# State space tail: the second half's factor products in four column groups of TensorE

### What is the reference?

```python
dtA = dt[:, None] * A
dC = C * (jnp.exp(dtA) - 1.0) / A
powers = jnp.exp(dtA[:, :, None] * jnp.arange(L))
K = 2.0 * jnp.einsum('dn,dnl->dl', dC, powers).real      # 512 channels x 512 steps
Kf = jnp.fft.rfft(K, n=2 * L, axis=-1)
```

### What was edited?

In the second half, product d goes to column group d mod 4: its output lies on partitions 32 (d mod 4) and up, at the same place in the bank as before. A group of products is copied out by two engines at once: ScalarE takes the partitions of column groups 0 and 1, VectorE those of 2 and 3, each with eight copies of 32 partitions x 64 elements in place of ScalarE's four of 32 x 256. TensorE waits for both engines before it reuses a pair of banks and before the spectrum. The first half is as it was, and so is the number of matmuls.

```diff
-                take_k(g)
+                take_k_half(g)
...
+            def take_k_half(g):
+
+                act.wait_ge(k_done, g + 1)
+                for e in range(2):
+                    for c in range(4):
+                        ins = act.copy(K[SR * c:SR * (c + 1), :, g * DG:(g + 1) * DG].rearrange("p i (b q e) -> p e i b q", b=2, e=4)[:, e, :, :, :],
+                                       ps[SR * e:SR * (e + 1), 2 * (g % 2):2 * (g % 2) + 2, :].rearrange("p b (q e i c) -> p e c i b q", e=4, i=4, c=4)[:, e, c, :, :, :])
+                ins.then_inc(k_out, 1)
...
@@ VectorE, between the two take_spectrum
+            for g in range(4, NDG):
+
+                dve.wait_ge(k_done, g + 1)
+                for e in range(2, 4):
+                    for c in range(4):
+                        ins = dve.tensor_copy(K[SR * c:SR * (c + 1), :, g * DG:(g + 1) * DG].rearrange("p i (b q e) -> p e i b q", b=2, e=4)[:, e, :, :, :],
+                                              ps[SR * e:SR * (e + 1), 2 * (g % 2):2 * (g % 2) + 2, :].rearrange("p b (q e i c) -> p e c i b q", e=4, i=4, c=4)[:, e, c, :, :, :])
+                ins.then_inc(k_out_high, 1)
...
@@ TensorE
+                    if g >= 6:
+                        pe.wait_ge(k_out_high, g - 5)
...
-                        ins = pe.matmul(ps[0:SR, 2 * u + d // 32, (d % 32) * SL:(d % 32 + 1) * SL],
-                                        right[h][:, :, e], left[h][:, :, e], start=True, stop=True)
+                        rows = slice(SR * (d % 4), SR * (d % 4 + 1)) if h else slice(0, SR)
+                        ins = pe.matmul(ps[rows, 2 * u + d // 32, (d % 32) * SL:(d % 32 + 1) * SL],
+                                        right[h][:, :, e], left[h][:, :, e], start=True, stop=True, skip_group_check=True)
...
                 pe.wait_ge(k_out, HD // DG * (h + 1))
+                if h:
+                    pe.wait_ge(k_out_high, HD // DG)
```

More of the change, by code:

```diff
@@ L1076, in state_space_spectrum @@
         k_out = ph.sem("k_out")
+        k_out_high = ph.sem("k_out_high")
         spec_done = ph.sem("spec_done")
```

### What did one profiled run look like?

The page is one execution under the profiler, slowest core; times in us unless marked ns, Lnnn a source line. Parts: engine busy times, 40 slices in busy tenths (PEclk is TensorE's granted clock), DMA queues, the critical chain, the costliest instruction groups (busy, mean ns, idle before and its releaser), DMA issues. The chain is left out here.

```text
span 3790.3 us, 67869 instructions
## 1 busy us (share of the span) xinstructions
PE 3195.7 (84%) x24192; PEld 1792.5 (47%) x24192; DVE 2408.1 (64%) x3732; ACT 1821.2 (48%) x2451; POOL 280.1 (7%) x172
## 2 busy tenths in 40 slices
PE   3878999999999999999973487787789769889998
PEld 1563665656565656565641233333343334444343
DVE  7936878787879797978744767777724132521222
ACT  5515767676767676867632266566510102400111
POOL 1200000000000000000000024433410000000000
PEclk8668999999999999999986777877899889989999
DMA  4533213130404040403102043433460220068998
GB/s 142 169 122 109 85 56 105 40 121 25 135 7 153 4 149 8 144 17 125 36 25 103 3 139 102 159 109 101 145 239 0 103 103 0 1 228 315 402 402 327
DMA packets 148241, 451.01 MB, mean 119 GB/s; under 512 B 16940, under 2 KB 37932, under 8 KB 146676
## 3 DMA queue, kind: packets, MB, share of 16 engines
q1 hardware_dynamic: 145908, 444.53, 33.4%
q0 software_dynamic: 2176, 4.33, 0.4%
HBM read 408.83 MB, written 20.05 MB: 113 GB/s over the span
## 5 line engine op out<-in xcount | busy, mean ns | idle before, releaser
L705 DVE TENSOR_TENSOR xh_prob_low<-xh_prob 128x1024 bf16<-128x1024 f32 x512 | 625.7, 1226 | 177.9 <-ACT xh_prob L599 177.9
L599 ACT ACTIVATE xh_prob<-xh_ps 128x1024 f32<-128x1024 f32 x512 | 523.0, 1024 | 272.7 <-PE xh_ps L505 260.8
L502 PE MATMUL xh_ps<-xh_v_parts,xh_prob 128*128 (+1 forms) x4096 | 422.0, 220 | 0.3 <-DVE xh_prob_low L705 0.3
L505 PE MATMUL xh_ps<-xh_v_parts,xh_prob_low 128*128 (+1 forms) x4096 | 409.0, 192 | 0.0
L490 PE MATMUL xh_ps<-xh_q_high,xh_k_parts 128*128 128x512 bf16 x1024 | 389.2, 380 | 14.4 <-ACT xh_q_low_max L592 10.3
L502 PEld LDWEIGHTS xh_ps<-xh_v_parts,xh_prob 128*128 128x128 bf16 x4096 | 367.9, 97 | 57.9 <-DVE xh_prob_low L705 0.4
L505 PEld LDWEIGHTS xh_ps<-xh_v_parts,xh_prob_low 128*128 128x128 bf16 x4096 | 362.1, 98 | 57.4
L492 PE MATMUL xh_ps<-xh_q_low_max,xh_k_high_one 128*128 128x512 bf16 x1024 | 389.0, 380 | 0.0
L574 ACT CAST xh_prob<-xh_ps 128x1024 bf16<-128x1024 f32 x384 | 375.8, 1014 | 27.0 <-PE xh_ps L481 22.1
L444 PE MATMUL xh_ps<-xh_ctx,x_wk 128*128 128x512 bf16 x1152 | 277.4, 387 | 38.5 <-DVE xh_k_parts L651 27.6
L459 PEld LDWEIGHTS xh_ps<-x_wv,xh_ctx 128*128 128x128 bf16 x4608 | 267.8, 100 | 53.9 <-issue 53.9
(11 more groups left out here) (456 smaller groups left out, 4305.7 us busy)
## 6 DMA issues: line engine op xcount, KB each, us to landing
xh_ctx<-ctx_parts SPq DMA_DIRECT2D x132, 768.0 KB, 4.3
tk_ctx<-ctxN SPq DMA_DIRECT2D x80, 768.0 KB, 4.4
moe_wg<-E_rg SPq DMA_DIRECT2D x24, 2048.0 KB, 22.5
moe_wu<-E_ru SPq DMA_DIRECT2D x24, 2048.0 KB, 19.1
moe_wd<-E_rd SPq DMA_DIRECT2D x24, 2048.0 KB, 21.7
tk_keys<-topk_keys SPq DMA_DIRECT2D x132, 132.0 KB
xh_k_high_one<-xh_k_parts SPq DMA_DIRECT2D x256, 64.0 KB, 2.0
ssm_context<-ctxT SPq DMA_DIRECT2D x16, 768.0 KB, 5.6
```

Of the source, the lines that this page charges most:

```text
L502: pe.matmul(ps[:, b, at:at + 2 * XE + 1], phigh[u][:, h, t * P:(t + 1) * P], vv[:, gt, h, 0:2 * XE + 1], start=(first and at == 0), stop=F ...
L505: ins = pe.matmul(ps[:, b, at + XE:at + 2 * XE + 1], plow[u][:, h, t * P:(t + 1) * P], vv[:, gt, h, XE:2 * XE + 1], start=False, stop=last ...
L599: act.activation(prob[u][:, :, :], ps[:, 2 + 2 * (u % 2):4 + 2 * (u % 2), :], ACT.Exp, scale=XSCALE).then_inc(p_ready, 1)
L705: dve.tensor_tensor(plow[u][:, :, :], prob[u][:, :, :], phigh[u], ALU.subtract).then_inc(p_low, 1)
```

### How long did it take before?

| | us |
|---|---|
| measured, median of 3 | 3790.24 (3785.69 to 3790.45) |
| profiled execution / its span | 3792.06 / 3790.3 |
| TensorE, VectorE, ScalarE, GpSimd busy over the span | 3195.7, 2408.1, 1821.2, 280.1 |
| line 1364, TensorE busy, both halves (1024 records) | 67.8 |
| 214 to 244 us: TensorE, VectorE, ScalarE busy | 29.12, 0.00, 5.29 |
| granted TensorE clock, 128.5 to 129.5 us (start of the first half's products) | 1.00 |
| granted TensorE clock, 130 to 136 us and 209.5 to 244 us | 0.50 |
| first half's first two groups, 256 records from 128.47 us | 16.94 |

### Did it help?

Change in run time: -0.38%.

| | before | after |
|---|---|---|
| measured, median of 10 runs each, us | 3791.1 | 3775.58 |
| ratio | | 0.9962 (95% interval 0.9952 to 0.9972) |
| profiled execution / its span, us | 3792.06 / 3790.3 | 3776.0 / 3774.2 |

A forecast was written before the change was run, and what follows sets the result against it. The prediction took TensorE, running alone for 51.7 us in the second half's products and spectrum, to bound the kernel there: 3790.2 - 15.8 (products) + 0.2 (last copy) = 3774.6 us, range 3763 to 3793.

The forecast's parts named there:

- the main mechanism: Second half's products: with four column groups in turn, the next load goes on beside the matmul of another group.
- Two terms of the sum: Second half's stretch: 15.8 us saved on the products, and about 0.2 us added by the last copy.
- the fp32 weight load or its hand-over to the matmul within one column group: Second half's products before the change: claimed to space records at 65.8 ns, after ruling out clock and issue.
- The size of the saving: Second half's products: 512 records at 35 ns, 17.9 us in place of 33.70, saving 15.8 us.
- the densest bf16 pairs of the trace: The gather's load and matmul pairs, 34.6 ns apart; the prediction took 35 ns from them as the new spacing.
- this step: Second half's copies: 1.7 us hidden within each 4.5 us group; only the last adds about 0.2 us to 1.48.
- The sum: Whole kernel: 3790.2 - 15.8 + 0.2 = 3774.6 us.

### Why was the prediction right, and where it missed?

The prediction was 3774.6 us (3763 to 3793), and 3775.58 was measured. The direction and the main mechanism held: consecutive products in different column groups overlap. Two terms of the sum were off, in opposite directions.

- **The main cause.** The 256 products of the second half ran alone on TensorE in 33.70 us, and in four column groups taken in turn they run in 15.22, which is 18.48 us off the path. With the same places and copies but the column groups in runs of 16 products, the products took 30.07 us and the kernel 3790.97, ratio 0.9996 (0.9986 to 1.0005), and inside a run the records were 65 ns apart as before: the turns bring the gain. With two groups in turn the products took 23.37 us and the kernel 3780.84. In the Trainium skill, "TensorEngine Tiling (Array Packing)", section "Key Properties", different tiles can load weights and multiply in parallel; a column group is such a tile, so by that rule neighbouring instructions gain when their groups differ, and the traces agree, 58.7 ns a record in runs and 29.7 in turn.
- **What spaced the products before.** I had named the fp32 weight load or its hand-over to the matmul within one column group. That was right in the main: with operands from neighbouring addresses and one column group, a record still took 53.7 ns of the 65.8. I had left out the strided reading (neighbouring values of a product lie 1,024 bytes apart), the other 12.1 ns. The granted clock gave none of the gain: it was 0.50 of 2.4 GHz, the lower level of 1.2, throughout the second half's products before and after.
- **The size of the saving: too small.** I took 35 ns from the densest bf16 pairs of the trace and so 17.9 us for the products. These pairs are no floor for 16 streamed columns: with neighbouring operands records came 14.6 ns apart inside a block. What kept the changed kernel from that is the strided weight load; with only the weights at neighbouring addresses it was 15.0 ns. That its mean of 29.7 ns lies near my 35 is luck, since I had no term for the reading. The term measured -18.5 us, not -15.8.
- **The copies: this step failed.** I said that they hide, except that the last group's adds 0.2 us. They cost 3.38 us in waits between groups and 1.87 at the end, 5.25 us in all. With half of them left out the stretch from the first product to the spectrum fell from 22.05 to 17.12 us. An undisturbed small copy takes 0.26 us on ScalarE and 0.27 on VectorE, not the 0.21 that I drew from larger ones, so eight take 2.2 us where four large ones took 1.5. Beside the slower products of the variant with the groups in runs, this made TensorE's wait before the spectrum 2.40 us in place of 1.57, and no wait stood between groups: size explains 0.83 of the 5.25 us. By my estimate 2.2 us would have been hidden between groups here too, behind about 3.8 us of products. The rest is that I had taken VectorE as done, when it still had its context part and two spectrum copies to do at the start of the products, and had priced these and the small copies as if TensorE beside them took nothing away. The products in four column groups stretched VectorE's context part from 1.75 to 5.16 us, the first half's spectrum copies from 1.28 to 2.69, and single small copies to 1.87; with operands at neighbouring addresses, as many products left the context part at 1.75 and every small copy under 0.29. So VectorE began its first copies at 217.07 us, 3.6 us after ScalarE, and was behind to the end.
- **The sum.** -18.48 + 3.38 + 1.87 = -13.2 us in this stretch, where I had -15.6. The two medians differ by 15.5 us, and the interval of the ratio, 10.6 to 18.2 us, holds both; nothing shows what the other 2.3 us are, and the executions of one kernel spread over 12 us. That the forecast lies within 1 us of the measured time is partly luck.

### What carries over to other kernels?

Small products with a weight load each, which leave most columns unused, can gain when consecutive ones go to different column groups. The order of issue counts: in turn the products went from 33.70 to 15.22 us, and with the same placement in runs of 16 only to 30.07. Before you count on hidden copies, ask what the faster engine takes from memory: a neighbour's instruction has its old duration only beside the old load. Here the layout is the next limit, as the values of a weight lie 1,024 bytes apart. With neighbouring values in their place, which gives a wrong K, the stretch took 15.67 us in place of 22.05 and VectorE's context part 2.90 in place of 5.16 (1.75 undisturbed). A layout that keeps the result was not tried, nor is known what writing the factors in it would cost.

### What did the runs show of the hardware?

- TensorE can slow VectorE and ScalarE. A VectorE subtraction that reads and writes SBUF alone, 128x1536, took 1.75 us beside strided products in one column group, 2.43 beside two in turn, 5.16 beside four, 2.90 beside four with neighbouring weights, and 1.75 beside four with both operands neighbouring. The Trainium skill, "SBUF — State Buffer", section "Who interferes with whom", says "PE and ACT never wait on anyone" and names the port pair shared by VectorE and GpSimd as the only contention. The measurement decides: GpSimd was idle in this stretch, VectorE was slowed, and ScalarE's 0.26 us copies took up to 1.87 us.
- The stride matters to TensorE's own loads: in four column groups, 32 fp32 weights per partition 1,024 bytes apart gave 29.7 ns a record on the mean, and neighbouring ones 15.0 inside a block. The Trainium skill, "SBUF — State Buffer", section "Door 1: The DMA port swizzle", says that SBUF has lines of 16 bytes and that each access that crosses to a new one pays a penalty; the direction agrees, and these runs don't show the size of a line.
- With neighbouring operands TensorE ran 166 records in 2.43 us and then paused three times for 1.30 to 1.98 us, with blocks of about 128 records starting 3.8 us apart, about 30 ns a record. Each time it went on 1.4 to 1.5 us after a 16 KB packet of the instruction queue had ended (211.79, 215.53 and 219.49 us; it went on at 213.21, 216.99 and 220.86). That points to the supply of instructions, though no run changed it. So the 14.6 ns of a block can't be kept up: all 512 records took 12.8 us from the first to the last, 25 ns each. In the changed kernel no such pause stands inside a block.
